# Shared expert and row scatters moved into the stages of the second attention's pipeline

### What does this kernel compute?

```python
def _L1_attn_ref(x, w_qkv, w_out):
    ...
    kv = fft(k) * fft(v)
    kv = jnp.cumsum(kv, axis=1)
    vals = jnp.fft.ifft(kv * jnp.conj(fq), axis=-1).real.astype(x.dtype)
    return vals.reshape(b, s, d) @ w_out

def _L1_ffn_ref(hidden_states, gate_w, shared_gate, shared_up, shared_down, r_gate, r_up, r_down):
    x = hidden_states.reshape(-1, h)
    shared_out = _swiglu(x, shared_gate, shared_up, shared_down)   # silu(x wg) * (x wu) @ wd
    logits = x @ gate_w.T
    top_id = jnp.argmax(logits, axis=-1)
    score = jax.nn.sigmoid(jnp.max(logits, axis=-1))
    xs = x * score[:, None]
    ...                                                            # expert top_id on xs
    return (shared_out + routed_out).reshape(b, s, h)
```

### What was edited?

The shared expert's two products run 7 turns behind, its down projection, the row assembly and the scatters 8 turns behind, all as stages of the same pipeline. The gated halves get buffers of their own, and `hs` has one copy instead of two. The products go key, value, query instead of key, query, value. The sigmoid of the scores is taken every two chunks instead of in two halves of eight. On ScalarE the copy of the shared output comes last in the assembly instead of first. `run_stages` unrolls all turns.

```diff
-    most = max(lag for lag, _ in stages)
-    peel = -(-(most + ring) // ring) * ring
-    for c in range(peel):
+    for c in range(n + max(lag for lag, _ in stages)):
         for lag, stage in stages:
             if 0 <= c - lag < n:
-                stage(c - lag, (c - lag) % ring)
-    if n > peel:
-        with eng.Fori(peel // ring, n // ring) as u:
-            r = u * ring
-            for s in range(ring):
-                for lag, stage in stages:
-                    k = s - lag
-                    stage(r + k if k > 0 else r - (-k) if k < 0 else r, k % ring)
-    for c in range(max(n, peel), n + most):
-        for lag, stage in stages:
-            if c - lag < n:
                 stage(c - lag, (c - lag) % ring)
...
         HELD = 6
-        SHARED_LAG = NCH + 1
-        EARLY = NCH // 2
+        SHARED_LAG = 7
+        EARLY = 2
         idx7 = sb("idx7", [P, ST_TILES], U32, p5)
...
         o7 = csum[:].rearrange("p a (b e) -> p (a b) e", e=E)
-        gs = kA
-        hs = qq
+        gs = sb("gs", [P, FB1, S], F32, p5)
+        hs = sb("hs", [P, FB1, S], F32, p5)
         row_in = [sem(f"row_in{k}") for k in range(RING)]
...
                     if late(c, 1):
+                        pe.wait_ge(p12_set, 2 * c)
+                    if c > SHARED_LAG:
+                        pe.wait_ge(hs_set, FB1 * (c - SHARED_LAG) - 1)
+                    pe.matmul(PS[:, 1, :], fold[:, 1, :], xT, start=True, stop=True)
+                    pe.matmul(PS[:, 2, :], fold[:, 2, :], xT, start=True, stop=True).then_inc(v5_done, 1)
+                    if late(c, 1):
                         pe.wait_ge(qq_set, c)
...
                         pe.wait_ge(lnB["steps"], (NCH - 1) * LN_SPLIT)
+                    if c > SHARED_LAG:
+                        pe.wait_ge(hs_set, FB1 * (c - SHARED_LAG))
                     pe.matmul(PS[:, 3, :], fold[:, 3, :], xT, start=True, stop=True)
                     pe.matmul(PS[:, 4, :], fold[:, 4, :], xT, start=True, stop=True).then_inc(q_done, 1)
-                    if late(c, 1):
-                        pe.wait_ge(p12_set, 2 * c)
-                    pe.matmul(PS[:, 1, :], fold[:, 1, :], xT, start=True, stop=True)
-                    pe.matmul(PS[:, 2, :], fold[:, 2, :], xT, start=True, stop=True).then_inc(v5_done, 1)
...
                     pe.wait_ge(p12_set, 2 * c + 2)
+                    if c > SHARED_LAG:
+                        pe.wait_ge(row_set, (c - SHARED_LAG) * ROW_STEPS)
                     if late(c, 1):
...
-                def shared_in(c):
+                def shared_in(c, s):
+                    if c == 0:
+                        pe.wait_ge(w8_in, 96)
                     pe.wait_ge(xT4_set, c + 1)
+                    ahead = c + SHARED_LAG
                     for f in range(FB1):
+                        if ahead < NCH:
+                            pe.wait_ge((p12_set, qq_set)[f], (2 * ahead + 2, ahead + 1)[f])
                         if c:
                             pe.wait_ge(hs_set, FB1 * (c - 1) + f + 1)
-                        elif f == 0:
-                            pe.wait_ge(p12_set, 2 * NCH)
-                        else:
-                            pe.wait_ge(qq_set, NCH)
                         pe.matmul(PS[:, 1 + 2 * f, :], sgu[:, f * P:(f + 1) * P], chunk_of(XT, c), start=True, stop=True)
...
-                def shared_rows(c):
+                def shared_rows(c, s):
                     pe.wait_ge(hs_set, FB1 * (c + 1))
-                    if c:
-                        pe.wait_ge(row_set, (c - 1) * ROW_STEPS + 1)
+                    if c + SHARED_LAG < NCH:
+                        pe.wait_ge(scan_set, c + SHARED_LAG + 1)
                     else:
                         pe.wait_ge(scan_set, NCH)
+                        pe.wait_ge(row_set, c * ROW_STEPS)
                     for t in range(NT):
                         for f in range(FB1):
-                            mm = pe.matmul(PS[:, 5, t * P:(t + 1) * P], hs[:, c % 2, f, t * P:(t + 1) * P],
+                            mm = pe.matmul(PS[:, 5, t * P:(t + 1) * P], hs[:, f, t * P:(t + 1) * P],
                                            sdn[:, f, :], start=(f == 0), stop=(f == FB1 - 1))
                     mm.then_inc(ys_done, 1)
-
-                def shared(c, s):
-                    if c == 0:
-                        pe.wait_ge(w8_in, 96)
-                    shared_in(c)
-                    if c:
-                        shared_rows(c - 1)
-                run_stages(pe, NCH, [(0, project), (6, ranks), (4, turn), (1, combine), (2, output), (5, logits),
+                run_stages(pe, NCH, [(0, project), (6, ranks), (4, turn), (1, combine), (2, output),
+                                     (SHARED_LAG + 1, shared_rows), (SHARED_LAG, shared_in), (5, logits),
                                      (1, lambda c, s: turn_x4(PAIRS - 1, 0) if c == 0 else None),
-                                     (2, lambda c, s: turn_x4(PAIRS - 1, 1) if c == 0 else None),
-                                     (SHARED_LAG, shared)])
-                shared_rows(NCH - 1)
+                                     (2, lambda c, s: turn_x4(PAIRS - 1, 1) if c == 0 else None)])
...
-                def scores(half):
-
-                    act.wait_ge(choose, ((half + 1) * EARLY - 1) * CHOOSE + 1)
-                    part = slice(half * EARLY * NT, (half + 1) * EARLY * NT)
+                def scores(c, s):
+
+                    if c % EARLY < EARLY - 1:
+                        return
+                    act.wait_ge(choose, c * CHOOSE + 1)
+                    part = slice((c + 1 - EARLY) * NT, (c + 1) * NT)
                     act.activation(score[:, part], mx[:, part], ACT.Sigmoid).then_inc(score_set, 1)
-                def shared_silu(c):
+                def shared_silu(c, s):
                     for f in range(FB1):
...
                             act.wait_ge(hs_set, FB1 * (c - 1) + f + 1)
-                        else:
-                            act.wait_ge(p12_set, 2 * NCH)
                         act.activation(gs[:, f, :], PS[:, 1 + 2 * f, :], ACT.Silu).then_inc(gs_set, 1)
-                def assemble(c):
-                    s = c % 2
+                def assemble(c, s):
                     if c >= 2:
                         act.wait_ge(row_out[s], (c - s) * 32)
-                    act.wait_ge(ys_done, c + 1)
-                    act.copy(row[:, s, :, E:2 * E],
-                             PS[:, 5, :].rearrange("p (t e) -> p t e", t=NT)).then_inc(row_set, 1)
                     act.wait_ge(x5_set, c + 1)
...
                                        scale=score[:, n:n + 1]).then_inc(row_set, 1)
-
-                def shared(c, s):
-                    shared_silu(c)
-                    if c:
-                        assemble(c - 1)
+                    act.wait_ge(ys_done, c + 1)
+                    act.copy(row[:, s, :, E:2 * E],
+                             PS[:, 5, :].rearrange("p (t e) -> p t e", t=NT)).then_inc(row_set, 1)
                 run_stages(act, NCH, [(0, copy_k), (3, out_rows), (0, copy_q), (6, copy_ranks), (4, copy_xT),
-                                      (5, copy_logits), (3, moe_rows),
+                                      (SHARED_LAG, scores), (SHARED_LAG, shared_silu), (5, copy_logits), (3, moe_rows),
                                       (1, lambda c, s: copy_x4(PAIRS - 1, 0) if c == 0 else None),
                                       (2, lambda c, s: copy_x4(PAIRS - 1, 1) if c == 0 else None),
-                                      (NCH, lambda c, s: scores(0) if c == 0 else None),
-                                      (NCH + 6, lambda c, s: scores(1) if c == 0 else None),
-                                      (SHARED_LAG, shared)])
-                assemble(NCH - 1)
+                                      (SHARED_LAG + 1, assemble)])
...
                 run_stages(pool, NCH, [(3, lambda c, s: rstd(ln4)(pool, c)), (1, spectra),
-                                       (2, lambda c, s: rstd(lnC)(pool, c))])
-                for c in range(NCH):
-                    scatter(c, c % 2)
+                                       (2, lambda c, s: rstd(lnC)(pool, c)), (SHARED_LAG + 1, scatter)])
...
                         dve.wait_ge(gs_set, FB1 * c + f + 1)
-                        if c > 1:
-                            dve.wait_ge(ys_done, c - 1)
-                        else:
-                            dve.wait_ge(p34_set, 2 * NCH)
-                        dve.tensor_tensor(hs[:, c % 2, f, :], PS[:, 2 + 2 * f, :], gs[:, f, :],
+                        if c:
+                            dve.wait_ge(ys_done, c)
+                        dve.tensor_tensor(hs[:, f, :], PS[:, 2 + 2 * f, :], gs[:, f, :],
                                           ALU.mult).then_inc(hs_set, 1)
...
                            + routing + [(2, lambda c, s: ln_bias(dve, c, lnC)),
-                                        (NCH + 6, lambda c, s: plan() if c == 0 else None),
```

(3 more changed lines are left out.)

### What did one profiled run look like?

The page is one execution under the profiler, slowest core; times in us unless marked ns, Lnnn a source line. Parts: engine busy times, 40 slices in busy tenths (PEclk is TensorE's granted clock), DMA queues, the critical chain, the costliest instruction groups (busy, mean ns, idle before and its releaser), DMA issues. The chain is left out here.

```text
span 1693.1 us, 34464 instructions
## 1 busy us (share of the span) xinstructions
PE 1540.3 (91%) x8456; PEld 842.1 (50%) x8456; DVE 1293.0 (76%) x3546; ACT 1167.3 (69%) x2450; POOL 710.4 (42%) x1011
## 2 busy tenths in 40 slices
PE   3999999999999999999949999999989987896995
PEld 2333333333333333333327777777755655554764
DVE  4899999999999999999845777777757884323774
ACT  1488888888888888888827776777734454563663
POOL 2224334344343444423341333333334442474887
PEclk7799999999999999999969999999999997997998
DMA  4232332223223232251000000000030000444542
GB/s 122 57 89 79 90 93 89 81 78 91 82 82 100 71 94 80 76 150 47 21 13 1 1 1 0 0 0 0 13 92 1 1 1 19 136 154 128 142 138 66
DMA packets 83649, 109.24 MB, mean 65 GB/s; under 512 B 15947, under 2 KB 48977, under 8 KB 83552
## 3 DMA queue, kind: packets, MB, share of 16 engines
q1 hardware_dynamic: 77152, 91.28, 18.8%
q0 software_dynamic: 6400, 16.82, 2.8%
HBM read 63.24 MB, written 40.08 MB: 61 GB/s over the span
## 5 line engine op out<-in xcount | busy, mean ns | idle before, releaser
L841 DVE TENSOR_REDUCE bmax<-PS 128x8 f32<-128x512 f32 x1024 | 651.4, 683 | 59.3 <-PE PS L579 57.0
L691 ACT ACTIVATE EX<-PS 128x512 f32<-128x512 f32 x1024 | 564.0, 603 | 102.2 <-PE PS L590 92.9
L579 PE MATMUL PS<-KR,QR 33*128 33x512 f32 x1024 | 408.4, 468 | 37.7 <-DVE bmax L841 24.7
L590 PE MATMUL PS<-QR,KR 64*128 64x512 f32 x1024 | 395.8, 459 | 1.6 <-ACT EX L691 1.5
L579 PEld LDWEIGHTS PS<-KR,QR 33*128 33x128 f32 x1024 | 166.0, 188 | 350.6 <-DVE bmax L841 296.1
L600 PE MATMUL PS<-EX,VS 128*9 128x512 f32 x2048 | 268.5, 596 | 1.2 <-ACT EX L691 1.2
L590 PEld LDWEIGHTS PS<-QR,KR 64*128 64x128 f32 x1024 | 161.3, 185 | 11.2 <-ACT EX L691 10.2
L1029 PE MATMUL PS<-pA,wb 128*128 128x512 f32 x640 | 154.6, 397 | 0.0
L776 POOL TENSOR_TENSOR m_diff<-m_prev,m_all 128x16 f32<-128x16 f32 x64 | 14.2, 222 | 311.2 <-DVE m_all L853 311.2
L1186 ACT ACTIVATE gelud<-PS,scales 128x512 f32<-128x512 f32 x128 | 88.3, 690 | 68.8 <-PE PS L1029 68.7
L1029 PEld LDWEIGHTS PS<-pA,wb 128*128 128x128 f32 x640 | 118.8, 188 | 26.5
(11 more groups left out here) (231 smaller groups left out, 2786.1 us busy)
## 6 DMA issues: line engine op xcount, KB each, us to landing
QR<-q_scr SPq DMA_DIRECT2D x256, 64.0 KB, 2.4
KR<-k_scr SPq DMA_DIRECT2D x256, 64.0 KB, 2.3
big<-row_scr SPq DMA_DIRECT2D x72, 192.5 KB, 2.4
k_scr<-partsB SPq DMA_DIRECT2D x42, 256.0 KB, 2.9
q_scr<-partsB SPq DMA_DIRECT2D x28, 256.0 KB, 2.9
X<-in_L_attn_x SPq DMA_DIRECT2D x16, 256.0 KB, 2.8
X<-x SPq DMA_DIRECT2D x16, 256.0 KB, 2.5
xB<-in_L_attn_x SPq DMA_DIRECT2D x14, 256.0 KB, 3.0
```

The lines of the kernel that those rows point to most:

```text
L579: pe.matmul(PS[:, bank_of(i, n), :], QR[rows, i, h // 2, t * P:(t + 1) * P], KR[rows, i, h // 2, :], start=True, stop=True).then_inc(tile_ ...
L590: pe.matmul(PS[:, RING3 + bank_of(j, n), :], KR[rows, j, h // 2, kt * P:(kt + 1) * P], QR[rows, j, h // 2, :], start=True, stop=True).then ...
L691: act.activation(EX[:, n % (2 * HG), :], PS[:, RING3 + bank_of(j, n), :], ACT.Exp, scale=SCALE).then_inc(ex_set, 1)
L841: dve.tensor_reduce(bmax[:, i % 2, n, :], PS[:, bank_of(i, n), :].rearrange("p (b k) -> p b k", k=BLK), AX_X, ALU.max).then_inc(tile_max, 1)
```

### How fast was the old version?

| | before |
|---|---|
| time, median of 3 | 1693.8 us |
| the profiled execution's own time | 1695.03 us |
| its span in the trace | 1693.1 us |
| mean granted clock of TensorE | 0.96 |
| TensorE busy | 1540.3 us (91%) |
| VectorE busy | 1293.0 us (76%) |
| ScalarE busy | 1167.3 us (69%) |
| GpSimd busy | 710.4 us (42%) |
| row scatters (L1850), 64 | 61.7 us, 964 ns each |

### What happened to the run time?

The edit cost 1.4% of the run time.

The changed kernel takes 1717.5 us, the median of 7 runs (1714.3 to 1726.2), where the kernel before took 1695.3 us beside it. The ratio is 1.014, with a 95% interval of 1.0122 to 1.0158: 22 us slower. The profiled execution has a span of 1717.1 us, against 1693.1 us before.

What follows compares the result with a forecast made beforehand. TensorE was taken to bound both stretches. Fused turns cost 56 us more, plus an 86 us drain: 142 against 139 us, 3 us lost; some 5 us of lower clock came on top, giving 1702 us, range 1682 to 1724.

Steps and rivals of the forecast that it cites:

- TensorE bounds both stretches, and fusing removes none of its work: Attention pipeline and shared expert: 9.82 us a turn and 5.22 us a chunk, about 15 us of TensorE when fused.
- A new loop runs through the gate multiply, behind the routing and in front of the next value product: Fused turns: from the logits some 2.4 us, 0.9 covered by the key product, so about 16.3 us a turn.
- That this loop is the one thing that holds the turn: Fused turns: only the gate multiply's loop was counted on top of about 15 us of TensorE, giving about 16.3 us.
- The drain takes 86 us, with 2 to 5 us idle in each of its eight turns: Drain to the last scatter: 5.2 us shared work a turn, remaining pipeline, and idle waits for gates and row assembly.
- The clock takes some 5 us more: Drain: its idle time should again lower TensorE's clock, costing some 5 us beyond the 3 us lost.
- The extra table loads fall into ScalarE's idle time: ScalarE in the fused pipeline: the added table loads were given no cost of their own.
- The other side: the gates come in time, turns of 15 us, a drain of 70 us, 1676 us: Fused turns and drain: strongest way to a gain, saving about 18 us; chance of a faster kernel 0.31.

### Why the prediction had the direction right and the size too small

In what follows the fill is turns 0 to 6 of the attention's pipeline, a fused turn is one of turns 7 to 15 that carries the shared expert beside the attention, and the drain is what follows up to the last scatter.

The main cause of the 22 us is the place that the shared stages were given in the queues of VectorE and ScalarE, not that they were fused. With the gate multiply moved ahead of the routing, the row assembly moved ahead of the silus, and key, query, value in the fill, the same fused pipeline took 1685.7 us, 32 us less than the change and 8 us less than the kernel before. Between the start of turn 0 and the last scatter that is 34.2 us: 13.2 in the nine fused turns, 17.8 in the drain and 3.2 in the fill. The first two, 31 us, belong to the places in the queues; the third belongs to the order of TensorE's products.

The prediction was 1702 us, 8 us slower than before; measured were 1717.5 us, 22 us slower. Step by step:

- **TensorE bounds both stretches, and fusing removes none of its work.** Right. The busy time of TensorE moved by 11 us in 1540, and with the waits gone a fused turn was 14.58 us, against 9.82 us for a plain one and 5.22 us for a shared chunk alone. The forecast took the sum of these, 15.0 us, which is 0.4 too much: TensorE had been idle for 3.3 us in the nine plain turns of the kernel before.
- **A new loop runs through the gate multiply, behind the routing and in front of the next value product.** Right, and near in size: 16.3 us were forecast for a fused turn (its terms, 15.0 and 2.4 less 0.9, give 16.5), 16.02 were measured. Nine turns cost 54.4 us more where 56 were forecast. That this is so close is in part luck: the eight full turns took 130 us as forecast, but as seven of 16.02 us and one of 17.7, which the forecast did not have. With the multiply moved ahead of the routing, the value product's wait for it, 9.6 us in all, disappeared.
- **That this loop is the one thing that holds the turn.** Here the reading was short. With the gate multiply alone moved ahead of the routing, the turn went to 15.89 us, not to 14.6, and the kernel to 1712.0 us. From the logits on, ScalarE did 2.35 us of row assembly ahead of the next key copy; output rows, residual, statistics and scan hung on that, and the down projection on the scan. A loop of 15.89 us had been hidden behind the one of 16.02 us; with the row assembly moved ahead of the silus as well, the turn was 14.58 us.
- **The drain takes 86 us, with 2 to 5 us idle in each of its eight turns.** The idle time was sized rightly: TensorE was idle for 32.5 us, 4.1 us a turn. Part of it was the down projection, which waited 10.6 us for the whole row assembly of the chunk before, whose copy of the shared output had been moved to the end. With that copy first again the drain was 94.8 us instead of 102.2, half of the gain being idle time and half products that ran at a higher clock.
- **The clock takes some 5 us more.** Right in kind, and this is the term of the sum that was mis-sized: the drain and the clock together were put at 91 us, and 102.2 us were measured. The granted clock of the drain was 0.80. Its eight down projections took 25.1 us in all, where eight at 2.02 us would take 16.2; so the lower clock took 9 us from these products alone. Fifteen matmuls without a use, put into TensorE's idle time in the drain, raised the granted clock there to 0.91 and made the drain 8.3 us shorter. The last two down projections then took 2.02 us each, where they had taken 3.43 and 3.33 us. The Trainium skill says in "TensorE: Matmul & The Clock Gate", section "What's actually happening", that the throttled state is the default and that activity releases it. The trace agrees: the added activity alone brought these products to the upper level.
- **The order of the products in the fill** was not in the sum. It cost 3.2 us: with the value product ahead of the query product, the value product of turn 1 waited 3.24 us for a VectorE that was still busy with the MLP's rows, and the clock fell behind that wait. With key, query, value in turns 0 to 6 the fill went from 63.2 to 60.0 us.
- **The extra table loads fall into ScalarE's idle time.** Right for all that the traces show: in the kernel of 1685.7 us all 17 loads of the pipeline are still there, and its fused turns are at TensorE's own pace.
- **The other side: the gates come in time, turns of 15 us, a drain of 70 us, 1676 us.** The mechanism exists, but only with the gate multiply and the row assembly moved ahead in their queues: turns of 14.58 us, a drain of 84.4 us and 1685.7 us.

The shares add up only roughly, since an opened wait lets the next one through: in the drain, the copy of the shared output put first saved 7.4 us, the added matmuls 8.3 us, and the gate multiply and the whole row assembly moved ahead 17.8 us. With the shared stages 6 and 7 turns behind instead of 7 and 8, 3.6 us of the trace were saved: the drain was 11.4 us shorter, the turns ahead of it 7.8 us longer. What stays open: the row assembly was not moved ahead of the silus by itself, so what it gives without the other two changes is not shown. In each kernel that kept the wait for the gate multiply one fused turn took 17.7 us, with the shorter lag two of them, as TensorE's clock fell for some 3 us behind that wait, in no fixed turn. In the two kernels without that wait no turn did. Why one such wait does it and the next does not wasn't settled. The last 2 us, from the last scatter to the experts, were not tried either; they were between 5.9 and 8.1 us in every kernel that had the fusion.

### What carries over to other kernels?

When a stage is hung into a software pipeline, its place in each engine's queue matters as much as its lag: here it paid to put it where its operands are ready, and not behind a step that waits for a later product of the same turn. Ask of every hand-over of a buffer what stands in that engine's queue between "ready" and "released", and follow the loop all the way round; after one loop is opened, look at once for the next of equal length: here single changes of order gave 3 to 9 us, and three together gave 32. And work that has a latency chain of its own fills a drain badly: moved in with the attention's last stages, the shared expert left TensorE idle for 32.5 us of the drain, against 27.9 us before.

### What did the runs show of the hardware?

- Added work can make a kernel faster: 15 matmuls of 128x512 in TensorE's idle time, with results nobody reads, took the kernel from 1717.5 to 1708.9 us, because products after them ran at the upper clock level (the granted clock of the drain rose from 0.80 to 0.91).
- A switch of ScalarE's tables took 1.28 us and nothing more that the trace shows. In a fused turn of the changed kernel ScalarE has a copy until 1391.76, the load from 1391.78 to 1393.06 and the sigmoid at 1393.07. The Trainium skill, "ScalarE: Activation LUTs", section "What ACT_TABLE_LOAD costs", has 1283 ns for the load, which this trace agrees with, and about 1380 ns of drain on top, 2.66 us in total, which none of the eight loads ahead of a sigmoid showed. The measurement decides: the 17 loads in the pipeline took 21.8 us of ScalarE's time, and none of TensorE's in the fused turns of the kernel of 1685.7 us, where TensorE had no idle time.
